# Queries without rope made inside the attention heads, and outputs of heads 0 to 11 kept in DRAM

### What does this kernel compute?

```python
x = L0_attn_hidden_states                       # [8, 2048, 2048]
x = _layernorm(x + _L0_attn_ref(x, ...))
x = _layernorm(x + _L0_ffn_ref(x, ...))

# _L0_attn_ref
q_a = hidden_states @ q_a_w.T                   # 2048 -> 1536
q = rmsnorm(q_a, q_a_ln_w) @ q_b_w.T            # 1536 -> 16 x 192
q_nope, q_pe = (q[..., :NOPE], q[..., NOPE:])   # 128 and 64 of each head
ckv, k_pe_raw = (ckv_full[..., :512], ckv_full[..., 512:])
kv = rmsnorm(ckv, kv_a_ln_w) @ kv_b_w.T
k_nope, v = (kv[..., :NOPE], kv[..., NOPE:])
scores = jnp.einsum('bhqd,bhkd->bhqk', query, key_s) * SCALE
scores = jnp.where(causal[None, None], scores, -jnp.inf)
probs = jax.nn.softmax(scores.astype(jnp.float32), axis=-1).astype(query.dtype)
attn = jnp.einsum('bhqk,bhkd->bhqd', probs, v)
return attn.transpose(0, 2, 1, 3).reshape(B, S, H * VD) @ o_w.T
```

### What does the change do?

The latent stage now makes only the queries without rope of head 0 and the 8 chunks with rope. `rqa` lies in `OX` (chunks 0 to 11) and outlives the stage; the queries of heads 1 to 15 are made in the heads, piece by piece: in slots 0, 4, 8 and 12 of head h-1, behind the transposes, always in bank 0 of `pM`. The other products of such a slot all go through bank 1. VectorE scales each piece on its way to `OX`. A head's queries and outputs lie in one of four places of `OX` (`home`); the outputs of heads 0 to 11 are stored to DRAM (`o_rows`) on the SyncE queue and loaded back once the last query is made. `PT` has one buffer where it had two. Weights of the output projection that were loaded early are now 15 chunks and not 14, of which 13, 14 and 15 come last.

```diff
-        rqa = sb("rqa_fm", [128, QLC * S])
+        rqa = OX[:, 0:QLC * S]
         qln, kln = T["qln_c"], T["kln_c"]
-        qa_w = [OX[:, j * D:(j + 1) * D] for j in range(QLC)]
+        qa_w = [sb(f"qa_w{j}", [128, D]) for j in range(QLC)]
...
-        chunks = [ch for j in range(8) for ch in (2 * j, 2 * j + 1, 16 + j)]
+        chunks = [0] + [16 + j for j in range(8)]
...
-                        dve.tensor_mul(OX[:, ch * S + piece * 512:ch * S + (piece + 1) * 512], pC[m % 4][:],
+                        dve.tensor_mul(OX[:, QLC * S + piece * 512:QLC * S + (piece + 1) * 512], pC[m % 4][:],
                                        rbc[:, tok]).then_inc(q_out, 1)
...
-        PT = [sb(f"PT{i}", [128, TC * 512]) for i in range(2)]
+        PT = sb("PT", [128, TC * 512])
...
+        def query_at(s):
+
+            h, i = s // TC + 1, s % TC
+            return (h, i // 4) if h < H and i % 4 == 0 else None
+
+        def home(h):
+
+            return (QLC + h % 4) * S
...
-                b = 1 - b
+                b = 1 if query_at(s) is not None else 1 - b
...
+                def load_query(h):
+                    after(gp, q_mm, 4 * (h - 3))
+                    gp.dma_start(out=qbw[h % 3], in_=io["qb_t"][h]).then_inc(qb_in[h % 3], 16)
...
-                        for hv in (13, 14, 4):
+                        for hv in (4,):
...
+                        gp.wait_ge(q_out, 4 * (H - 1))
+                        for hv in (0, 1, 2, 3, 13, 14, 15):
...
+                    if r % TC == TC - 1 and r // TC + 4 < H:
+                        load_query(r // TC + 4)
...
+            @blk.sync
+            def _(sp):
+                for h in range(H - 4):
+                    sp.wait_ge(o_out, NP * (h + 1))
+                    sp.dma_start(out=T["o_rows"][h], in_=OX[:, home(h):home(h) + S]).then_inc(o_st[h % 4], 16)
+                sp.wait_ge(q_mm, 4 * (H - 1))
+                for i in range(4):
+                    sp.wait_ge(o_st[i], 16 * (H - 4) // 4)
+                for h in range(H - 4):
+                    sp.dma_start(out=OX[:, h * S:(h + 1) * S], in_=T["o_rows"][h]).then_inc(T["o_back"], 16)
...
+                    if qc % 4 == 0 and g == 0 and h > 0:
+                        pe.wait_ge(q_out, 4 * (h - 1) + qc // 4 + 1)
...
-                        pe.matmul(bank, OX[:, h * S + qc * 128:h * S + (qc + 1) * 128], k[:, c:c + n],
+                        pe.matmul(bank, OX[:, home(h) + qc * 128:home(h) + (qc + 1) * 128], k[:, c:c + n],
...
+                def queries(s):
+                    if query_at(s) is None:
+                        return
+                    h, piece = query_at(s)
+                    take_bank(0)
+                    pe.wait_ge(qb_in[h % 3], 16 * ((h + 2) // 3))
+                    for k in range(QLC):
+                        mm = pe.matmul(pM[0][:], qbw[h % 3][:, k * 128:(k + 1) * 128],
+                                       rqa[:, k * S + piece * 512:k * S + (piece + 1) * 512],
+                                       start=(k == 0), stop=(k == QLC - 1))
+                    mm.then_inc(q_mm, 1)
+                    freed[0] = (q_out, 4 * (h - 1) + piece + 1)
...
-                                       PT[n % 2][:, kt * 512 + q0:(kt + 1) * 512], start=(kt == 0), stop=(kt == last))
+                                       PT[:, kt * 512 + q0:(kt + 1) * 512], start=(kt == 0), stop=(kt == last))
...
+                    queries(s)
...
-                    after(act, pv, n - 1)
-                    dst = PT[n % 2][:].rearrange("p (k q) -> p k q", q=512)
+                    after(act, pv, n)
+                    dst = PT[:].rearrange("p (k q) -> p k q", q=512)
...
-                        act.copy(OX[:, (n // NP) * S + (n % NP) * 512:(n // NP) * S + (n % NP + 1) * 512],
+                        act.copy(OX[:, home(n // NP) + (n % NP) * 512:home(n // NP) + (n % NP + 1) * 512],
...
+                def query_piece(h, piece):
+                    dve.wait_ge(q_mm, 4 * (h - 1) + piece + 1)
+                    if h >= 4:
+                        dve.wait_ge(o_st[h % 4], 16 * (h // 4))
+                    tok = slice(piece * 512, (piece + 1) * 512)
+                    dve.tensor_mul(OX[:, home(h) + piece * 512:home(h) + (piece + 1) * 512], pM[0][:],
+                                   rbc[:, tok]).then_inc(q_out, 1)
...
-                    after(dve, pv, n - 1)
-                    dst = PT[n % 2][:].rearrange("p (k q) -> p k q", q=512)
+                    after(dve, pv, n)
+                    dst = PT[:].rearrange("p (k q) -> p k q", q=512)
...
+                    if query_at(s) is not None:
+                        query_piece(*query_at(s))
...
+                pe.wait_ge(T["o_back"], 16 * (H - 4))
...
+        T["ow_in"], T["o_back"] = open_sems(nc, es, "ow_in o_back")
+        T["o_rows"] = nc.dram_tensor("o_rows", [H, 128, S], BF16).ap()
...
-        T["ow_early"] = [13, 14, 4, 5, 6, 7, 8, 9, 10, 11, 0, 1, 2, 3]
+        T["ow_early"] = [4, 5, 6, 7, 8, 9, 10, 11, 0, 1, 2, 3, 13, 14, 15]
```

More of the change, by code:

```diff
@@ L60, in latent @@
         f0 = NR * QL
-        cosf = free[:, f0:f0 + S]
-        sinf = free[:, f0 + S:f0 + 2 * S]
+        cosf = free[:, f0 + 2 * S:f0 + 3 * S]
+        sinf = free[:, f0 + 3 * S:f0 + 4 * S]
         cRotT = sb("cRotT", [128, 128])
@@ L65, in latent @@
         ones = sb("ones32", [128, 128], F32)
-        rbc = free[:, f0 + 2 * S:f0 + 4 * S].bitcast(F32)
+        rbc = free[:, f0:f0 + 2 * S].bitcast(F32)
         f1 = f0 + 4 * S
@@ L116, in _ @@
                 for j in range(QLC):
-                    gp.dma_start(out=qa_w[j], in_=io["qa_t"][j]).then_inc(w_in[LATC + 1 + j], 16)
+                    gp.dma_start(out=qa_w[j][:], in_=io["qa_t"][j]).then_inc(w_in[LATC + 1 + j], 16)
                 for n in range(4, 7):
@@ L357, in ps @@
             return es.enter_context(nc.psum_tensor(name, list(shape), F32))
-        free = T["spare"][:, 2 * D:]
-        kfm = [free[:, i * S:(i + 1) * S] for i in range(2)]
-        vt = [free[:, 2 * S + i * TC * 256:2 * S + (i + 1) * TC * 256] for i in range(2)]
+        OX = T["OX"]
+        free, q_end = T["spare"], 3 * QL + 2 * S
+        qbw = [free[:, i * QL:(i + 1) * QL] for i in range(3)]
+        rbc = free[:, 3 * QL:q_end].bitcast(F32)
+        kfm = [sb(f"kfm{i}", [128, S]) for i in range(2)]
+        vt = [free[:, q_end + i * TC * 256:q_end + (i + 1) * TC * 256] for i in range(2)]
         kw = [sb(f"kw{i}", [128, LAT]) for i in range(2)]
-        f0 = 2 * S + 2 * TC * 256
-        vw = [free[:, f0 + i * LATC * 256:f0 + (i + 1) * LATC * 256] for i in range(2)]
+        vw = [sb(f"vw{i}", [128, LATC * 256]) for i in range(2)]
+        rqa = OX[:, 0:QLC * S]
         E = [sb(f"E{i}", [128, S]) for i in range(NE)]
-        PT = [sb(f"PT{i}", [128, TC * 512]) for i in range(2)]
+        PT = sb("PT", [128, TC * 512])
         Dg = [sb(f"Dg{i}", [128, 128]) for i in range(ND)]
@@ L370, in attention @@
         pM = [ps(f"pM{i}", [128, 512]) for i in range(2)]
-        cI, cMask, c_fm, OX, Qp = T["cI"], T["cMask"], T["c_fm"], T["OX"], T["Qp"]
+        cI, cMask, c_fm, Qp = T["cI"], T["cMask"], T["c_fm"], T["Qp"]
         kpe = [T["kpe_lo"], sb("kpe_hi", [128, S])]
         kw_in = open_sems(nc, es, "a_kw0 a_kw1")
+        qb_in = open_sems(nc, es, "a_qb0 a_qb1 a_qb2")
+        o_st = open_sems(nc, es, "a_o_st0 a_o_st1 a_o_st2 a_o_st3")
+        q_mm, q_out = open_sems(nc, es, "a_q_mm a_q_out")
         vw_in = open_sems(nc, es, "a_vw0 a_vw1")
@@ L456, in _ @@
                 gp.dma_start(out=kpe[1][64:128, :], in_=kpe[0][0:64, :]).then_inc(khi_in, 16)
+                def load_query(h):
+                    after(gp, q_mm, 4 * (h - 3))
+                    gp.dma_start(out=qbw[h % 3], in_=io["qb_t"][h]).then_inc(qb_in[h % 3], 16)
                 for h in range(3):
                     load_weights(h)
+                    load_query(h + 1)
                 def load_out(hv):
@@ L475, in _ @@
                         gp.wait_ge(vprod, H * 4)
-                        for hv in range(4):
+                        gp.wait_ge(q_out, 4 * (H - 1))
+                        for hv in (0, 1, 2, 3, 13, 14, 15):
                             load_out(hv)
@@ L1095, in build_program @@
         T["OX"] = sb(es, "OX", [128, DC * S], side="right")
-        T["ow_in"] = open_sems(nc, es, "ow_in")[0]
+        T["ow_in"], T["o_back"] = open_sems(nc, es, "ow_in o_back")
+        T["o_rows"] = nc.dram_tensor("o_rows", [H, 128, S], BF16).ap()
         T["h_fm"] = h_fm = sb(es, "h_fm", [128, IC * S // 2])
```

### What did one profiled run look like?

How to read it: one execution, slowest core, us unless ns; L and a number is a source line. 1 busy time by engine, 2 the same in 40 slices (tenths; PEclk the granted TensorE clock), 3 DMA queues, 4 the chain that set the end, 5 groups by cost and what they waited for, 6 DMA issues and landing times.

```text
span 3628.7 us, 49321 instructions; the slowest of 8 cores (3610.3 to 3628.7 us)
## 1 busy us (share of the span) xinstructions
PE 3314.5 (91%) x17144; PEld 1591.6 (44%) x17144; DVE 1201.6 (33%) x2163; ACT 887.6 (24%) x1700; POOL 348.1 (10%) x627
## 2 busy tenths in 40 slices
PE   7999996777777777789999999999999999999998
PEld 3444443444444444344444444444444444444443
DVE  2334445655665566545411101101221111110114
ACT  2221004665666566512201010100001010010001
POOL 1000001111111111100000000000000000000000
PEclk9999998999999989899999999999999999999999
DMA  9211210000001000153345554556667665655555
GB/s 160 45 22 27 36 30 15 6 7 3 7 6 30 10 17 12 31 140 106 116 76 76 76 77 75 80 77 110 111 117 162 123 112 90 111 76 76 88 87 145
DMA packets 82810, 251.39 MB, mean 69 GB/s; under 512 B 8656, under 2 KB 19024, under 8 KB 80400
## 3 DMA queue, kind: packets, MB, share of 16 engines
q0 software_dynamic: 52784, 178.90, 32.7%
q1 hardware_dynamic: 28640, 65.14, 5.4%
q10 hardware_dynamic: 1152, 4.19, 0.3%
HBM read 393.01 MB, written 33.55 MB: 118 GB/s over the span
## 4 chain that ended last, share of the span: by engine, by line
PE 56%; DVE 1%; DMA 0%; issue 0%; ACT 0%; DVEq 0%; POOL 0%; ACTq 0%; POOLq 0%
PE pF L876 34%; PE pF L899 16%; PE pF L854 6%; DMA h_fm<-ow_l 0%; PE pF L841 0%; DVE bst L1053 0%; DVE OX L1051 0%; DVE OX L1049 0%; PE pF L913 0%; DVE OX L1065 0%; DVE mv L1055 0%; ACT rstd L955 0%; DVE rstd L1060 0%; DVE rstd L1057 0%; ACT L955 0%
## 5 line engine op out<-in xcount | busy, mean ns | idle before, releaser
L876 PE MATMUL pF<-OX,fw 128*128 128x512 bf16 x5632 | 1216.2, 379 | 2.4 <-DVE OX L968 1.3
L876 PEld LDWEIGHTS pF<-OX,fw 128*128 128x128 bf16 x5632 | 550.9, 98 | 666.7 <-issue 3.0
L899 PE MATMUL pF<-fw,h_fm 128*128 128x512 bf16 x2656 | 573.6, 379 | 0.0
L1003 DVE SCALAR_TENSOR_TENSOR h_fm<-pF,ups_sb,sil 128x512 bf16<-128x512 f32 x176 | 132.0, 750 | 1053.9 <-PE pF L876 1047.6
L899 PEld LDWEIGHTS pF<-fw,h_fm 128*128 128x128 bf16 x2656 | 259.9, 98 | 313.4
L947 ACT ACTIVATE sil<-pF,gates_sb 128x512 f32<-128x512 f32 x176 | 120.8, 688 | 1055.2 <-PE pF L876 1054.8
L607 ACT ACTIVATE E<-pD,astat 128x1024 bf16<-128x1024 f32 (+7 forms) x384 | 335.5, 874 | 96.8 <-DVE astat L655 86.8
L543 PE MATMUL pM<-Dg,E 128*128 128x128 bf16 x2176 | 226.4, 237 | 119.0 <-ACT PT L595 43.3
L526 PE MATMUL pD<-h_fm,OX 128*128 128x512 bf16 (+3 forms) x640 | 229.2, 358 | 85.6 <-ACT E L607 83.3
L652 DVE TENSOR_REDUCE astat<-pD 128x1 f32<-128x1024 f32 (+7 forms) x256 | 252.9, 988 | 78.4 <-PE pD L531 74.9
L148 PE MATMUL pL<-h_fm,OX 128*128 128x512 bf16 x1024 | 233.6, 389 | 32.5 <-DMA h_fm<-xq 31.1
(11 more groups left out here) (118 smaller groups left out, 2102.2 us busy)
## 6 DMA issues: line engine op xcount, KB each, us to landing
fw<-gate_l POOLq DMA_DIRECT2D x88, 512.0 KB, 6.0
fw<-up_l POOLq DMA_DIRECT2D x88, 512.0 KB, 5.8
fw<-down_q POOLq DMA_DIRECT2D x88, 512.0 KB, 5.9
h_fm<-qb_t POOLq DMA_DIRECT2D x24, 384.0 KB, 4.4
h_fm<-xq POOLq DMA_DIRECT2D x16, 512.0 KB, 14.1
h_fm<-ow_l POOLq DMA_DIRECT2D x16, 512.0 KB, 6.3
x1p<-x SPq DMA_DIRECT2D x8, 1024.0 KB, 7.3
dsb<-x SPq DMA_DIRECT2D x8, 1024.0 KB, 6.6
```

The costliest lines, as they stand in the source:

```text
L876: mm = pe.matmul(P[b][:], ring[n % R][:, d * 128:(d + 1) * 128], OX[:, d * S + c0:d * S + c0 + HT], start=(d == 0), stop=(d == DC - 1))
L899: mm = pe.matmul(P[tc][:], h_fm[:, ii * GT + tc * 128:ii * GT + (tc + 1) * 128], ring[n % R][:, i4 * 512:(i4 + 1) * 512], start=(ii == 0), ...
```

### How fast was the old version?

| what | value |
|---|---|
| median time | 3628.45 us |
| the profiled execution's own time | 3630.42 us |
| its span on the slowest core | 3628.7 us |
| latent stage, up to about | 547 us |
| attention, about | 547 to 1543 us |
| output projection and feed-forward network, from about | 1557 us |
| TensorE busy over the span | 3314.5 us (91%) |
| VectorE busy | 1201.6 us (33%) |
| ScalarE busy | 887.6 us (24%) |
| GpSimd busy | 348.1 us (10%) |
| DMA, mean | 69 GB/s |

### What did the forecast say?

The prediction took TensorE to bound the latent stage, and the heads to leave it waiting for exponentials and bank copies; -152 + 111 = -41, with -9 for the clock, gave -50 us: 3578 us, range 3515 to 3645.

### Faster or slower?

Change in run time: +2.3%.

The kernel became slower: the ratio of its time to that of the kernel before is 1.0228 (95% interval 1.0168 to 1.0288). The profiled execution took 3700.55 us, where the one before took 3630.42; these two lie 1.9% apart. In some executions one die is held at a lower clock, whatever the kernel; these are left out of every ratio here, and the plain median of all four timings of the changed kernel, 3781.81 us, holds two of them. The other timing that counts is 3728.95 us. The text compares 3700.55 us with 3630.42 us, and the spans of their slowest cores, 3698.9 us with 3628.7.

A forecast was written before the change was run, and what follows sets the result against it.

The forecast's parts named there:

- the growth of the heads: Heads: 159 us of added matmuls, less 78 us taken in by idle time, plus 30 us of bank waits, +111 us net.
- the bank rule: Query slots in the heads: transposes queue in bank 1; half of each 0.68 us wait is new, 2 us a head, 30 us.
- The latent stage: Before the heads: 720 matmuls removed, 159 us, less 7 us because VectorE would pace the rope groups, -152 us net.
- The absorbed share: Heads: each query piece lets ScalarE and VectorE catch up, saving 1.3 us of following waits, 78 us in all.
- The clock: TensorE: denser work should be granted a slightly higher clock, put at -9 us.
- DRAM and the single PT buffer: Heads: output stores and loads beside work using DMA engines 0.03 of their time, costing nothing; no term for one PT buffer.
- The way to the slower side: Heads: nothing absorbed, every bank wait new, 159 + 60 = 219 us against 152, 3695 us; slower by over 1% 0.12.

### Why was the prediction wrong?

The prediction was 3578 us, 50 us less than before; the kernel took 3700.55 us, where the one before took 3630.42, and the ratio of their times was 1.0228. It saw the two sides of the change rightly, 159 us of matmuls taken from a stage that TensorE fills and put into one that it does not. It sized the second side, the growth of the heads, at 111 us, and it was 237. Two terms of that sum failed: the share of the moved work that idle time would take in, too large by 74 us, and the price of the bank rule, too small by 52.

*The latent stage: right but for 7 us.* It put the gain at 152 us: 720 matmuls of 0.22 us, less 7 us because VectorE would set the pace of the groups of the chunks with rope (13 matmuls each). The heads began 159.3 us earlier. The 7 us did not come: back to back, these groups ran every 2.81 us, which is TensorE's own 13 x 0.216 us, and VectorE's four operations took 2.76.

*The main cause of the slowdown: the bank rule, mis-sized.* In a slot (the work between two rows of 128 queries) that also makes a piece of a query, every other product goes through one PSUM bank, so each group of transposes waits until the one before it has been copied out. The prediction had the mechanism and priced it at 2 us a head, 30 us in all, taking half of each wait as new. With the banks used in turn and all else kept, the kernel took 3618.7 us in place of 3700.55: the rule costs 82 us, and without it the change would not have been slower (ratio to before 0.9979). Put alone into the kernel before, where it moves no work, the rule made the heads 57 us longer in the mean of the cores and the kernel 54 us. The waits in one slot came out at 1.0 to 1.1 us each, where the prediction counted half of 0.68; the 0.68 was a mean over waits of a kernel whose banks alternate. About 35 of the 82 us are no waits at all but the same matmuls taking longer, a cost that the sum did not have. The slot after one with a query also starts in the bank that the query has just filled: 25.3 us of waits over the kernel, of which 9.9 us stay with the banks in turn.

*The absorbed share: the step that failed most.* The prediction let idle time take in 1.3 us of each piece (12 matmuls, 2.65 us), 78 us in all, because TensorE was idle for 24 of 100 us. With 11 of the 12 matmuls of each piece left out, a head of the changed kernel was 9.3 to 10.3 us shorter, depending on the core, while those 44 matmuls take 9.5 us at the full clock: none of it was absorbed. With the banks in turn the same cut gave 8.1 to 8.6 us a head, and TensorE's busy time fell by 119 us while the span fell by 125, so idle time took in nothing there either. TensorE's idle time in the heads was 243 us before, 257 us with the pieces and the banks in turn, and 302 us in the changed kernel: it grew. Of the 159 us moved, the heads paid 155 with the banks in turn. The waits for exponentials did shrink, from 5.1 to 2.4 us a head, as foreseen, but some 7 us a head came back as waits for copies out of the banks. That the idle time is held in place by the loop of scores, maximum and exponential, or by other steps that depend on one another, is an argument, and no run isolated it.

*The clock: wrong in sign for this kernel.* The prediction gave 9 us back for a denser TensorE. Over the whole kernel the same number of matmuls kept TensorE busy for 3335.5 us, not 3314.5. The 720 matmuls of the pieces took about 0.28 us each (203 us of busy time), not 0.22. Yet the direction was right for the move itself: with the banks in turn TensorE was busy for 3299.0 us, 15 us less than before, at a granted clock of 0.95 in the heads, where it was 0.92 before and 0.93 in the changed kernel. It is the bank rule that took this gain away. The low clock behind a sparse stretch is not repaired by moving one piece. With the banks in turn most pieces of slot 0 still took 4.0 to 5.3 us; placed ahead of the transposes they took 2.75, but the low clock fell on the work behind, busy time did not fall, and the kernel gained only 16 us.

*DRAM and the single PT buffer: no cost seen.* Stores and loads of the outputs and the one PT buffer were said to cost nothing or were left out of the sum. The buffer alone in the kernel before gave a ratio of 0.9989 (0.9969 to 1.0009). With the banks in turn and 1 of 12 matmuls, a head was 1.9 us longer than before, 0.9 us of it the matmuls left. So the traffic and the further copies together come to about 1 us a head, 16 us in all. No run took the traffic out alone.

*The sum.* -159 for the latent stage, +237 for the heads (82 for the rule and 155 for the rest of the pieces), and -7 for a shorter wait for the last weights of the output projection, which the prediction left out, make +71; the spans differ by 70. The way to the slower side that the prediction named, nothing absorbed and every bank wait new, put the heads at +219 us and the kernel at 3695 us. That is the mechanism that happened. That its total lies within 6 us is in part luck: it priced the rule at 60 us and not 82, and that is mostly made up for by 14 us that the two ends of the kernel gained beyond it and by 4 us less for the moved work.

### What carries over to other kernels?

Idle time of an in-order engine is not room for work until the row of waits says which wait a piece would fill; as a first estimate, take the moved work at its full price, and ask for what is gained where it leaves. When a new product takes a bank out of an alternation, count the groups that then follow one another in the other bank and price each at a full round from one start to the next (1.5 us here), not at the mean of the waits that the alternation had left. A stretch made sparse by such waits can be paid twice, since the work behind it may run at the lower clock. Before two busy times are compared, compare the numbers of matmuls that stand behind them: here 327 missing ones hid 21 us.

### What was not expected of the hardware?

The low clock behaves like a debt that moves. Behind 6.2 us in which TensorE was busy for 1.82, a piece of 12 matmuls took 5.04 us at a granted clock of 0.53. With that piece ahead of the transposes it ran at 1.00 in 2.7 us, and a stretch of 13.3 us behind them ran at 0.62; TensorE's busy time over the kernel was 3308.0 us, no less than the 3299.5 us with the piece behind them. And a change of one line that touched only which bank a product goes to, with no instruction added, made the kernel before 1.6% slower.
